# Graph and linear attention kernel: features of the queries in turned layout, heads in pairs, norm factors and one-hots moved

## The chip, the cores and the metric

One core of one Trainium2 chip. The metric is device time in microseconds of one execution of the whole program, the median of the runs. The engines are named as in the profile: PE (TensorE, matrix products; PEld its weight loads), DVE (VectorE), ACT (ScalarE), POOL (GpSimd), SP (SyncE, which here only issues transfers).

## The reference, cut to what matters

Two layers, each of graph attention over 50000 edges, a global mixing and a mixture of experts, work on 3125 nodes of 256 features. The part that the change rewrites is the mixing of the first layer, with 8 heads of D = 32. Here x is the node table after a normalisation:

```python
qkv = (x @ Wqkv.T + bqkv).reshape(B, N, 3, H, D)   # q, k, v; scale = D ** 0.25
v1 = concatenate([ones, v], axis=-1)
qn = normalize(q * scale) * (scale * temperature)
kn = normalize(k) * scale
vN = v1 / N
kv_mod = einsum('bhni,bhnj,bhne->bhije', kn, kn, vN)
kv = einsum('bhnd,bhne->bhde', kn, vN)
vsum = sum(vN, axis=-2)[:, :, None, :]
y = 0.5 * einsum('bhni,bhnj,bhije->bhne', qn, qn, kv_mod) + scale**2 * einsum('bhnd,bhde->bhne', qn, kv) + scale**4 * vsum
y_norm, y = y[..., :1], y[..., 1:]
out = (y / y_norm) @ Wproj.T + bproj               # heads joined
```

So each head needs all products of two of its 32 values, the 32 values, and a one. Products i times i+s are formed for shifts s = 0 to 16 only (the others repeat them): 17 x 32 + 32 + 1 = 577 features (FEAT), in 5 chunks of 128 lanes, of which the last has 65. The sum over nodes of features times values, with weights, is `k.mixed`; a query's output is its features times `k.mixed`.

The second layer's graph attention sums, for every edge, a row of a table with a weight into the edge's target node: twice, once for 4 heads and once for 1.

## The kernel before, in words

The 3125 nodes are 25 tiles of 128 (NT), taken in 5 groups (NG) of 5 (GT). Edges are sorted by target and handled in 112 batches of 4 x 128 edges (BATCH, NB). The stages run one after the other, each a block in which every engine has its own list of instructions and semaphores order them; a barrier stands between stages. Within a list, order is what is written in the code: an instruction that waits holds all behind it on its engine.

**project_first** (L353). Each group is normalised by DVE, turned by PE, copied by ACT into `xT`; then PE multiplies each tile with 1536 columns of weights in three banks (L447), DVE adds the bias to each (L404), ACT copies columns 512 to 768 into `k.node` (L426), SP stores keys and values of the edges and the mixing's keys, values and queries (`mix_qkv`) in DRAM (L375, L376).

**attend_first** (L564). POOL gathers table rows for each batch by indirect DMA (L470); one-hot matrices of the targets are formed by ACT: Abs of the distance of lane and target (L604), then Relu of one minus it (L608). PE, DVE and ACT form scores and weighted sums.

**mix_keys** (L690). For each group SP loads keys and values (L720) into one buffer, after the last values of the group before are formed. DVE squares and sums the keys (L675, L677) and clamps (L748), POOL raises to the power -1/2 (L732), DVE scales the keys twice side by side into `double` (L685), so that a shifted window of it is a rotation. Per tile DVE forms values (L759, L760), copies the 32 plain values of each head into `phi` (L762) and forms all products of a tile in one instruction (L669). The product instruction of a group's fifth tile stands behind the norms of the next group, while POOL works. PE sums features times values (L801, L803), the heads by turns on lanes 0 to 32 and 64 to 96. At the end the sums are turned and scaled into `k.mixed` (L782), 33 columns a head, the first of which is the divisor.

**mix_queries** (L816). The same steps form the queries' features with nodes on the lanes. PE turns every head's 577 features (L1012, L1015), ACT copies them (L957, L961), PE multiplies with `k.mixed` (L1023, L1026), head by head, 128 columns each. The heads' outputs are turned back (L981), DVE divides by the first column (L891, L893), they are turned again (L989), projected (L996) and added to `k.x` (L899, L902). SP loads the queries of a group in one transfer (L865).

**edge_sums** (L2059), run twice. POOL gathers four times 128 rows a batch (L470, up to four batches ahead of DVE's weighting, L2133). DVE forms the one-hots of batch b+1 (`edge_hot`, L477, four instructions at L482), waits for the rows of batch b and weights them, and adds the finished sums of batch b-1 (L538). PE multiplies one-hots and weighted rows (L526), ACT copies the weights (L2120). Beside this each run does a mixing step of the second layer, one node tile in four batches: the first run the keys (L1612 to L1699: PE projects, DVE reduces and centres, ACT squares and takes roots), the second the queries.

Names: `after(eng, sem, v)` waits if v is above zero; `BEHIND` and `BEHIND3` say how many tiles back the last user of a double or triple buffer is; `loop` runs the first pass written out and the rest as a register loop.

## Time and profile before

| what | us |
|---|---|
| median of 3 runs | 4928.79 |
| lowest and highest | 4923.03, 4938.08 |
| the profiled execution's own time | 4916.86 |
| its span | 4915.2 |
| mean granted TensorE clock in it | 0.823 |

The span runs from the first to the last instruction of the program in the profile. Busy times count an engine's own work; waiting, branching and issuing of transfers are not counted. PEclk is the clock that PE was granted, as a share of 2.4 GHz. In the views below, a row's number behind the bar is busy time in us and the mean length of one instruction in ns; then the idle time of the engine just ahead of these instructions and what ended it ("issue": nothing that the profile shows). PE executes each product of 32-bit numbers as two records.

### The profile page before, as it was taken

The page shows a single profiled execution, that of the slowest core. Times are in us where ns is not written, and L with a number is a line of the kernel's source. Part 1 is how long each engine was busy: PE and PEld are TensorE (multiplying, and loading weights), DVE is VectorE, ACT ScalarE, POOL GpSimd, SP SyncE. Part 2 cuts the span into 40 slices and gives each one's busy share as a digit, 9 for nine tenths or more (in the row PEclk, how much of TensorE's full clock was granted, in tenths as well). Part 3 has the DMA queues.
Part 4 walks back from the last instruction along what each step waited for, and adds up shares of the span by engine and source line. Part 5 has one row for each costly group of instructions (what it writes and reads, how often), then busy time and mean ns, then how long its engine had stood idle before and what let it go on. Part 6 is the DMA issues. An engine that isn't in the chain of part 4 may idle for free. (4 is left out here: it accounts for less than half of the span.)

```text
span 4915.2 us, 64463 instructions
## 1 busy us (share of the span) xinstructions
PE 3440.9 (70%) x17517; PEld 2473.4 (50%) x17518; DVE 2552.5 (52%) x4954; ACT 1107.1 (23%) x2378; POOL 1694.3 (34%) x1615
## 2 busy tenths in 40 slices
PE   6877776559997888999957556655554666642793
PEld 2456665227775665777746534443443444432462
DVE  3578877664443211222249966666565555553233
ACT  1244443003333222222217500000100000001231
POOL 1377776120010100000000076666303777753003
PEclk9999999879998998999975578787755677665896
DMA  3466665100002000000014332222254333334113
GB/s 116 144 184 189 193 182 147 32 19 12 6 5 73 0 0 1 1 0 0 0 40 138 102 104 84 85 81 85 64 171 127 94 95 94 95 108 149 59 58 102
DMA packets 196344, 397.94 MB, mean 81 GB/s; under 512 B 35865, under 2 KB 96520, under 8 KB 196232
## 3 DMA queue, kind: packets, MB, share of 16 engines
q0 software_dynamic: 83840, 248.54, 17.8%
q1 hardware_dynamic: 112424, 148.40, 9.3%
q8 instruction: 42, 0.69, 0.1%
q14 instruction: 38, 0.31, 0.0%
HBM read 348.42 MB, written 48.79 MB: 81 GB/s over the span
## 5 line engine op out<-in xcount | busy, mean ns | idle before, releaser
L470 POOL DMA_INDIRECT sums_rows<-z_table,sums_index x896 | 927.6, 1035 | 344.1 <-issue 258.8
L526 PE MATMUL sums_p_sum<-sums_weighted,sums_hot 128*128 128x260 f32 (+1 forms) x1792 | 620.4, 507 | 514.3 <-DVE sums_weighted L2133 451.1
L526 PEld LDWEIGHTS sums_p_sum<-sums_weighted,sums_hot 128*128 128x128 f32 x1792 | 436.7, 253 | 685.6 <-issue 595.1
L470 POOL DMA_INDIRECT attend_first_rows<-kv_table,attend_first_index x448 | 461.4, 1030 | 153.7 <-issue 131.0
L2133 DVE TENSOR_TENSOR sums_weighted<-sums_rows,second_odds 128x1024 f32<-128x1024 f32 x224 | 272.9, 1218 | 135.3 <-DMA sums_rows<-z_table,sums_index 135.2
L515 PE MATMUL attend_first_p_look<-first_node,attend_first_hotT 128*128 x904 | 233.6, 403 | 141.5 <-DVE attend_first_product L635 141.0
L482 DVE TENSOR_SCALAR sums_hot<-kept_lane,edges_rel 128x128 f32<-128x128 f32 x904 | 202.8, 298 | 219.6 <-issue 213.9
L1336 DVE SCALAR_TENSOR_TENSOR experts_y<-experts_pS,experts_gate,experts_y 128x256 f32<-128x256 f32 x200 | 96.8, 484 | 346.9 <-PE experts_pS L1445 346.9
L2023 PE MATMUL odds_banks<-odds_es_parts,odds_hots 128*128 128x100 bf16 (+1 forms) x2688 | 187.5, 234 | 121.3 <-DVE odds_hots L1871 64.0
L515 PEld LDWEIGHTS attend_first_p_look<-first_node,attend_first_hotT 128*128 128x128 f32 x904 | 168.6, 196 | 205.3 <-issue 185.1
L538 DVE TENSOR_TENSOR edges_sums<-edges_sums,sums_p_sum 128x260 f32 (+1 forms) x448 | 188.8, 422 | 85.7 <-PE sums_p_sum L526 52.1
L1374 ACT ACTIVATE experts_act<-experts_pW,experts_offset,experts_scale 128x640 f32<-128x640 f32 x160 | 141.5, 885 | 403.9 <-PE experts_pW L1421 403.9
L526 PE MATMUL attend_first_p_sum<-attend_first_weighted,attend_first_hot 128*128 128x264 f32 x896 | 227.9, 398 | 0.4 <-DVE attend_first_weighted L628 0.4
L2023 PEld LDWEIGHTS odds_banks<-odds_es_parts,odds_hots 128*128 128x128 bf16 x2688 | 152.4, 122 | 140.8 <-DVE odds_hots L1871 64.0
L2120 ACT COPY sums_weighted<-second_odds 128x16 f32 (+3 forms) x224 | 44.3, 198 | 732.8 <-PE sums_p_sum L526 724.6
L1026 PE MATMUL mix_queries_pH<-mix_queries_headT,mixing_mixed 128*33 128x128 f32 x1600 | 202.5, 273 | 0.0
L1421 PE MATMUL experts_pW<-experts_hT,first_experts_w_hidden 128*128 128x320 f32 x640 | 199.3, 471 | 0.0
L801 PE MATMUL mix_keys_long<-mix_keys_phi,mix_keys_vals 128*33 128x512 f32 x400 | 118.5, 690 | 110.2 <-DVE mix_keys_phi L669 110.2
L635 DVE TENSOR_TENSOR attend_first_product<-attend_first_p_look,attend_first_rows 128x1024 f32<-128x1024 f32 x112 | 137.1, 1225 | 88.0 <-DMA attend_first_rows<-kv_table,attend_first_index 73.0
L1421 PE MATMUL experts_pW<-experts_act,first_experts_w_deep 128*128 128x320 f32 x640 | 178.8, 432 | 0.0
L1445 PE MATMUL experts_pS<-first_experts_w_out,experts_act 128*128 128x256 f32 x800 | 178.4, 379 | 0.0
L526 PEld LDWEIGHTS attend_first_p_sum<-attend_first_weighted,attend_first_hot 128*128 128x128 f32 x896 | 161.8, 190 | 30.3 <-DVE attend_first_weighted L628 0.8
(412 smaller groups left out, 6201.0 us busy)
## 6 DMA issues: line engine op xcount, KB each, us to landing
odds_cast<-rows_dram SPq DMA_DIRECT2D x224, 256.0 KB, 3.5
sums_rows<-z_table,sums_index POOLq DMA_INDIRECT x896, 2.8
mix_qkv<-project_first_outs SPq DMA_DIRECT2D x25, 384.0 KB
slots<-route_zeros SPq DMA_DIRECT2D x60, 128.0 KB, 1.7
slot_experts_rows<-slots SPq DMA_DIRECT2D x60, 128.0 KB
results<-slot_experts_y SPq DMA_DIRECT2D x58, 128.0 KB
attend_first_rows<-kv_table,attend_first_index POOLq DMA_INDIRECT x448, 3.7
kv_table<-project_first_outs SPq DMA_DIRECT2D x25, 256.0 KB
```

The source lines that it names most:

```text
L470: pool.indirect_dma_start(t.rows[:, u, m, :], None, table, bass.IndirectOffsetOnAxis(ap=t.index[:, half, at:at + 1], axis=0)).then_inc(s.r ...
L482: ins = dv.tensor_scalar(t.hot[:, u % DEEP, m, :], k.lane[:, :], k.rel[:, bass.ds(b * BATCH + m, 1)], None, ALU.is_equal)
L515: ins = pe.matmul(into[:, m, :], t.hotT[:, u % 2, m, :], node[:, bass.ds(windows[m // SUB], 1), :], start=True, stop=True)
L526: ins = pe.matmul(t.p_sum[:, u % 2 * BP + m, 0:width], t.hot[:, u % DEEP, c, :], t.weighted[:, u % 2, c, 0:width], start=n == 0, stop=n == ...
L538: dv.tensor_tensor(into, into, t.p_sum[:, c:c + 1, 0:width], ALU.add).then_inc(s.added, 1)
L635: dv.tensor_tensor(product[:, :, :], look[:, :, :], t.rows[:, u, :, 0:C], ALU.mult).then_inc(products_ready, 1)
L1026: ins = pe.matmul(to, k.mixed[:, m, h * VW:(h + 1) * VW], headT[:, h % 3, m, :], start=False, stop=m == 3)
L1374: ac.activation(to, pW[n % 2][:, :, 0:HALF], ACT.Relu, bias=offset[:, layer, m * NE + e:m * NE + e + 1], scale=scale[:, layer, m * NE + e: ...
L1421: ins = pe.matmul(pW[n % 2][:, half, 0:HALF], weights[:, e, c, m * P:(m + 1) * P], moving, start=c == 0, stop=c == KC - 1)
L1445: ins = pe.matmul(pS[n % 2][:, 0:C], act[layers - 1][:, e % 2, m, j * P:(j + 1) * P], wo[:, e, m, :], start=m == 0, stop=m == MC - 1)
L2023: ins = pe.matmul(p_es[:, (u // EB) % 2, at:at + NT * H], hots[:, u % 2, m // SUB, 0, m % SUB * P:(m % SUB + 1) * P], es_parts[:, part, :, ...
L2133: dv.tensor_tensor(t.weighted[:, u % 2, :, 0:C].rearrange("p m (h d) -> p m h d", h=H), t.rows[:, u, :, :].rearrange("p m (h d) -> p m h d ...
```

## The change

1. *project_first* gets the factors of both norms. ACT squares the mixing's keys and queries of each tile, DVE sums them by head one tile later (`measure`), and after the last tile clamps, ACT's square root, DVE's reciprocal and the temperature give `k.factor`, kept in SBUF. The sums of squares and the power on POOL go from both mixing stages.
2. *mix_keys* copies the plain values into `phi` on ACT, and DVE forms the fifth tile's products in place. `k.mixed` gets 64 columns a head: 32 of outputs and 32 times the divisor's column.
3. *mix_queries* is written anew. The scaled queries are turned by PE (2 transposes a tile), copied by ACT, and stored twice, one copy below the other, in a DRAM table with one row per head and feature (64 rows a head) and one column per node. From it SP loads for each head 22 blocks of 32 lanes x 640 nodes: the head four times one under the other (`one`), 16 rotations (`many`), and for the last chunk two (`rest`). A ring has room for four heads. DVE multiplies three chunks in one instruction and the last 32 lanes in another, POOL the fourth chunk. PE multiplies the heads in pairs, one to lanes 0 to 63 and one to lanes 64 to 127, 320 columns at a time. Since the divisor stands on 32 lanes beside the output, DVE takes a reciprocal of the whole pair (128 x 640) and multiplies lanes by lanes; the result is already turned for the projection.
4. *edge_sums* takes its one-hots from ACT, in the way of attend_first (`edge_near`).

```diff
+                        if real(n, 1):
+                            measure(n - 1, (j - 1) % GT % 2)
...
                 loop(dv, NG - 1, group)
                 group(NG - 1, True)
+                measure(NT - 1, (GT - 1) % 2)
+                dv.wait_ge(norm2_ready, NT)
+                dv.tensor_scalar(norm2[:, :, 0, :], norm2[:, :, 0, :], 1e-24, ROOT4 ** -2, ALU.max, ALU.mult)
+                dv.tensor_scalar(norm2[:, :, 1, :], norm2[:, :, 1, :], ROOT4 ** 2, 1e-24, ALU.mult, ALU.max).then_inc(clamped, 1)
+                dv.wait_ge(rooted, 1)
+                dv.reciprocal(k.factor[:, :, :, :], root[:, :, :, :]).then_inc(factored, 1)
+                dv.wait_ge(factored, 1)
+                dv.scalar_tensor_tensor(out=k.factor[:, :, 1, :], in0=k.factor[:, :, 1, :], scalar=ROOT4 ** 2,
+                                        in1=spread(temper[:, :], 1, NT), op0=ALU.mult, op1=ALU.mult)
...
                         ac.wait_ge(outs_ready, CH * n + 2)
-                        ac.copy(k.node[:, bass.ds(n, 1), :], outs[:, u:u + 1, 512:768]).then_inc(kept, 1)
+                        ac.copy(k.node[:, bass.ds(n, 1), :], outs[:, u:u + 1, 512:768])
+                        ac.wait_ge(outs_ready, CH * n + CH)
+                        after(ac, norm2_ready, n - BEHIND[j] + 1)
+                        ac.activation(square[:, u, :, :], outs[:, u, 768:W].rearrange("p (w c) -> p w c", w=3)[:, 0:3:2, :],
+                                      ACT.Square).then_inc(squared, 1)
                 loop(ac, NG, group)
+                ac.wait_ge(clamped, 1)
+                ac.activation(root[:, :, :, :], norm2[:, :, :, :], ACT.Sqrt).then_inc(rooted, 1)
...
-def edge_hot(dv, b, u, k, t, s, free):
-    after(dv, free, b - DEEP + 1)
+def edge_near(ac, b, u, k, t, s):
+    after(ac, s.hot_ready, b)
     for m in range(BATCH):
-        ins = dv.tensor_scalar(t.hot[:, u % DEEP, m, :], k.lane[:, :], k.rel[:, bass.ds(b * BATCH + m, 1)], None, ALU.is_equal)
-    ins.then_inc(s.hot_ready, 1)
+        ins = ac.activation(t.distance[:, m, :], k.lane[:, :], ACT.Abs, bias=k.rel[:, bass.ds(b * BATCH + m, 1)], scale=-1.0)
+    ins.then_inc(s.distance_ready, 1)
+    ac.wait_ge(s.distance_ready, b + 1)
+    after(ac, s.summed, b - DEEP + 1)
+    ac.activation(t.hot[:, u % DEEP, :, :], t.distance[:, :, :], ACT.Relu, bias=k.ones[:, 0:1], scale=-1.0).then_inc(s.hot_ready, 1)
...
                 def group(g):
+                    for j in range(GT):
+                        n, u = g * GT + j, BUF3[j]
+                        ac.wait_ge(s.doubled, g + 1)
+                        after(ac, summed, n - BEHIND3[j] + 1)
+                        ac.copy(phi[:, u, :, SHIFTS * D0:FEAT - 1], double[:, j, :, 0:D0]).then_inc(line_ready, 1)
+                loop(ac, NG, group)
...
                     dv.wait_ge(kv_in, 32 * (g + 1))
-                    feature_norms(dv, g, keys, square, norm2, s)
-                    dv.tensor_scalar(norm2[:, :, :], norm2[:, :, :], 1e-24, ROOT4 ** -2, ALU.max, ALU.mult).then_inc(clamped, 1)
-                    if real(g, 1):
-                        feature(g * GT - 1, GT - 1)
-                    dv.wait_ge(factor_ready, g + 1)
                     after(dv, phi_ready, g * GT)
-                    feature_double(dv, g, keys, factor, double, s)
+                    after(dv, line_ready, g * GT)
+                    feature_double(dv, g, keys, k.factor[:, bass.ds(g * GT, GT), 0, :], double, s)
                     for j in range(GT):
                         n, u = g * GT + j, BUF3[j]
                         after(dv, summed, n - BEHIND3[j] + 1)
...
-                        dv.tensor_copy(phi[:, u, :, SHIFTS * D0:FEAT - 1], double[:, j, :, 0:D0]).then_inc(vals_ready, 1)
-                        if j < GT - 1:
-                            feature(n, j)
+                                         k.share[:, bass.ds(n, 1)], None, ALU.mult).then_inc(vals_ready, 1)
+                        feature(n, j)
                 loop(dv, NG, group)
-                feature(NT - 1, GT - 1)
...
+                        dv.tensor_scalar(into[:, :, 0:D0], found[:, :, 1:VW], weight, None, ALU.mult)
+                        ins = dv.tensor_scalar(into[:, :, D0:2 * D0], found[:, :, 0:1].broadcast_to([hi - lo, H0, D0]),
                                                weight, None, ALU.mult)
                     ins.then_inc(kept, 1)
...
+HEAD = 2 * D0
+RING = 4
+LOADS_Q = 22
...
+                    sp.wait_ge(stored, 256 * (g + 1))
+                    for h in range(H0):
+                        n, u = g * H0 + h, h % RING
+                        after(sp, pair_done, n // 2 - 1)
+                        for r in range(4):
+                            sp.dma_start(one[r * D0:(r + 1) * D0, u, :], spots(h, 0, D0, g)).then_inc(unit_in[u], 16)
+                        for c in range(4):
+                            for r in range(4):
+                                sp.dma_start(many[r * D0:(r + 1) * D0, u, c, :], spots(h, 4 * c + r, D0, g)).then_inc(unit_in[u], 16)
+                        sp.dma_start(rest[0:D0, u, :], spots(h, D0 // 2, D0, g)).then_inc(unit_in[u], 16)
+                        sp.dma_start(rest[D0:2 * D0, u, :], spots(h, 0, D0, g)).then_inc(unit_in[u], 16)
+                for g in range(NG):
+                    group(g)
...
+                    for h in range(H0):
+                        u = h % RING
+                        pool.wait_ge(unit_in[u], 16 * LOADS_Q * (2 * g + h // RING + 1))
+                        pool.tensor_tensor(many[:, u, 3, :], many[:, u, 3, :], one[:, u, :], ALU.mult).then_inc(last_ready, 1)
                 loop(pool, NG, group)
...
+                def scale(g, u):
+                    queries = q[:, u, :, :].rearrange("p t (h d) -> p t h d", h=H0)
+                    dv.wait_ge(q_in[u], 16 * (g // 2 + 1))
+                    dv.tensor_tensor(queries, queries, spread(k.factor[:, bass.ds(g * GT, GT), 1, :], 3, D0), ALU.mult).then_inc(scaled, 1)
+                def feature(n, u, g, h):
+                    dv.wait_ge(unit_in[u], 16 * LOADS_Q * (2 * g + h // RING + 1))
+                    dv.tensor_tensor(many[:, u, 0:3, :], many[:, u, 0:3, :], spread(one[:, u, :], 1, 3), ALU.mult).then_inc(most_ready, 1)
+                    dv.tensor_tensor(rest[0:D0, u, :], rest[0:D0, u, :], one[0:D0, u, :], ALU.mult).then_inc(rest_ready, 1)
...
+                def divide(n, m, u):
+                    pair = pH[m % 2][:, :, 0:HALF]
+                    dv.wait_ge(pair_done, n + 1)
+                    dv.reciprocal(recip[:, m % 2, :].rearrange("p (a b) -> p a b", a=2), pair).then_inc(recip_ready, 1)
...
+                    for lo in range(2):
...
+                                               pair[lo * HEAD:lo * HEAD + D0, :, :],
...
+                def group(g, u, last=False):
+                    for h in range(H0):
+                        n = g * H0 + h
+                        feature(n, h % RING, g, h)
+                        if h % 2 == 0 and h > 0:
+                            divide(g * 4 + h // 2 - 1, h // 2 - 1, u)
+                        if h == 0 and real(g, 1):
+                            divide(g * 4 - 1, 3, 1 - u)
+                        if 3 <= h and real(g, 1):
+                            add((g - 1) * GT + h - 3, h - 3)
+                        if h == 1 and not last:
+                            scale(g + 1, 1 - u)
+                scale(0, 0)
+                for g in range(NG):
+                    group(g, g % 2, g == NG - 1)
+                divide(NG * 4 - 1, 3, (NG - 1) % 2)
+                for j in range(GT):
+                    add((NG - 1) * GT + j, j)
...
+                def keep(g):
+                    for j in range(GT):
+                        ac.wait_ge(turned, g * GT + j + 1)
+                        if j == 0:
+                            after(ac, stored, 256 * g)
+                        ac.copy(qT[:, :, j * P:(j + 1) * P], pT[j % 2][:, :, :]).then_inc(kept, 1)
+                    ac.wait_ge(kept, (g + 1) * GT)
+                    for c in range(KC):
+                        for n in range(2):
+                            for h in range(4):
+                                ac.dma_start(spots(4 * c + h, n * D0, D0, g), qT[h * D0:(h + 1) * D0, c, :]).then_inc(stored, 16)
...
+                def pair(n, m):
+                    pe.wait_ge(most_ready, 2 * n + 2)
+                    pe.wait_ge(rest_ready, 2 * n + 2)
+                    pe.wait_ge(last_ready, 2 * n + 2)
+                    after(pe, yT_ready, n - 1)
+                    for half in range(2):
+                        cols = slice(half * HALF, (half + 1) * HALF)
+                        for c in range(FCH):
+                            for h in (2 * m, 2 * m + 1):
+                                u, lanes = h % RING, slice(h % 2 * HEAD, (h % 2 + 1) * HEAD)
+                                if c < FCH - 1:
+                                    ins = pe.matmul(pH[m % 2][lanes, half, 0:HALF], k.mixed[:, c, h * HEAD:(h + 1) * HEAD],
+                                                    many[:, u, c, cols], start=c == 0, stop=False)
...
+                    ins.then_inc(pair_done, 1)
...
+                turn(0, 0)
+                for g in range(NG):
                     for m in range(H0 // 2):
+                        if m == 1 and g + 1 < NG:
+                            turn(g + 1, (g + 1) % 2)
+                        pair(g * 4 + m, m)
+                        if m > 0 and g > 0:
+                            for j in ((0, 1), (2, 3), (4,))[m - 1]:
+                                project((g - 1) * GT + j, j, (g - 1) % 2)
+                for j in range(GT):
+                    project((NG - 1) * GT + j, j, (NG - 1) % 2)
...
+                    pe.wait_ge(s.hot_ready, b + 1)
                     pe.wait_ge(s.weights_ready, b + 1)
             @block.scalar
             def _(ac):
+                edge_near(ac, 0, 0, k, t, s)
                 def slot(b, u, i, windows):
                     after(ac, s.summed, b - 1)
                     ac.copy(t.weighted[:, u % 2, :, C:W], k.odds[:, bass.ds(b * BATCH, BATCH), 0:H]).then_inc(s.weights_ready, 1)
+                    edge_near(ac, b + 1, u + 1, k, t, s)
             @block.vector
             def _(dv):
-                edge_hot(dv, 0, 0, k, t, s, s.summed)
                 def slot(b, u, i, windows):
-                    edge_hot(dv, b + 1, u + 1, k, t, s, s.summed)
                     dv.wait_ge(s.rows_in[u], (i + 1) * 16 * BATCH)
```

## Rows read from the trace of the kernel before

**Rows 1.** Page, part 1: engine, busy us (share of the span), instructions

```profile
PE 3440.9 (70%) x17517; PEld 2473.4 (50%) x17518; DVE 2552.5 (52%) x4954; ACT 1107.1 (23%) x2378; POOL 1694.3 (34%) x1615
```

**Rows 2.** Windows, stage by stage: length, busy times, clock, DMA share, GB/s

```profile
36.90:195.80 158.90, 139.44 (x350) 63.23 (x350) 70.28 (x155) 25.73 (x56) 11.46 (x6) 1.00 0.30 118
195.80:839.70 643.90, 495.60 (x2256) 388.95 (x2256) 506.71 (x672) 305.83 (x796) 475.41 (x476) 0.98 0.65 183
839.70:1087.70 248.00, 131.41 (x830) 50.85 (x830) 166.34 (x139) 0.00 (x0) 51.97 (x10) 0.78 0.09 27
1087.70:1555.40 467.70, 425.64 (x3254) 345.82 (x3254) 187.28 (x180) 165.72 (x300) 34.42 (x9) 0.96 0.03 8
2821.80:3510.00 688.20, 411.18 (x1317) 279.15 (x1318) 452.36 (x1015) 59.68 (x190) 470.30 (x476) 0.80 0.31 89
3750.00:4389.00 639.00, 388.52 (x1046) 268.12 (x1046) 330.38 (x817) 31.16 (x138) 469.38 (x476) 0.70 0.32 92
```

**Rows 3.** Groups by line, DVE in the keys (839.7 to 1087.7)

```profile
L669 DVE TENSOR_TENSOR mix_keys_phi<-mix_keys_double 128x4352 f32<-128x4352 f32 x25 | 117.2, 4686 | 0.0
...
L685 DVE TENSOR_TENSOR mix_keys_double<-mix_keys_kv,mix_keys_factor 128x1280 f32<-128x1280 f32 x10 | 14.5, 1488 | 33.9 <-POOL mix_keys_factor L732 33.9
```

**Rows 4.** The tile kv: squares (min/median/max, first and last start), and waits

```profile
L675 DVE TENSOR_TENSOR mix_keys_square<-mix_keys_kv x5: 1491/1492/1493, 846.1 to 1028.4; 128x1280 f32<-128x1280 f32 x5
...
  DMA mix_keys_kv<-mix_qkv: 33.0, 5
```

**Rows 5.** Groups by line in the first projection (36.9 to 195.8)

```profile
L447 PE MATMUL project_first_pM<-project_first_w,project_first_xT 128*128 128x512 f32 x300 | 131.2, 598 | 0.0
...
L404 DVE TENSOR_TENSOR project_first_outs<-project_first_pM,project_first_bias 128x512 f32<-128x512 f32 x75 | 50.7, 690 | 70.2 <-PE project_first_pM L447 70.0
```

**Rows 6.** Groups by line and form: DVE's reciprocals

```profile
L1112 DVE RECIPROCAL layer_first_rec<-layer_first_den 128x40 f32<-128x40 f32 x5 | 2.0, 403 | 0.2
...
L1312 DVE RECIPROCAL experts_total<-experts_total 128x5 f32<-128x5 f32 x5 | 1.0, 190 | 0.2
```

**Rows 7.** Windows: one tile's sums of the keys after a pause, and without

```profile
895.10:901.00 5.90, 5.74 (x32) 1.95 (x32) 0.03 (x1) 0.00 (x0) 5.90 (x1) 0.71 0.00 0
1063.00:1067.00 4.00, 4.00 (x32) 1.56 (x32) 4.00 (x3) 0.00 (x0) 0.00 (x0) 1.00 0.00 0
```

**Rows 8.** By tile: POOL and DVE instructions beside one another (min/median/max)

```profile
L732 POOL TENSOR_TENSOR mix_keys_factor<-mix_keys_norm,kept_power x5: 6795/11132/11132, 849.4 to 1031.7; 128x40 f32<-128x40 f32 x5
...
L1115 DVE TENSOR_TENSOR layer_first_mean<-edges_sums,layer_first_rec x5: 1492/3189/3427, 1556.3 to 1753.6; 128x1280 f32<-128x1280 f32 x5
...
L1101 POOL TENSOR_TENSOR layer_first_result<-layer_first_mid,layer_first_b x5: 2877/2890/2895, 1582.1 to 1807.9; 128x1280 f32<-128x1280 f32 x5
```

**Rows 9.** Timeline of SP (start, duration), and a window with dense transfers

```profile
1854.69 0.37 SPq L1279 DMA_DIRECT2D experts_wr<-in_w_r_dram  x1
1855.11 0.36 SPq L1280 DMA_DIRECT2D experts_bo<-in_b_o_dram  x1
...
4431.83 46.48 SPq L2359 DMA_DIRECT2D slots<-route_zeros  x60
...
1570.00:1575.00 5.00, 3.85 (x17) 2.59 (x16) 1.27 (x3) 1.08 (x3) 0.68 (x1) 0.91 1.09 384
```

**Rows 10.** Waits in 2821.8 to 3510: total us, times, longest

```profile
DVE sums_mix_total L1624 <- PE sums_mix_banks L1689: 67.4, 25, 3.5
...
POOL sums_rows L470 <- DVE sums_weighted L2133: 39.2, 17, 3.0
...
POOL sums_index L465 <- DVE sums_weighted L2133: 23.1, 20, 1.2
```

**Rows 11.** Groups: one-hots on DVE (2821.8 to 3510), on ACT (195.8 to 839.7)

```profile
L482 DVE TENSOR_SCALAR sums_hot<-kept_lane,edges_rel 128x128 f32<-128x128 f32 x452 | 100.1, 294 | 96.2 <-issue 96.2
...
L604 ACT ACTIVATE attend_first_distance<-kept_lane,edges_rel 128x128 f32<-128x128 f32 x456 | 145.5, 393 | 5.3 <-SPq L123 5.2
...
L608 ACT ACTIVATE attend_first_hot<-attend_first_distance,kept_ones 128x512 f32<-128x512 f32 x114 | 82.3, 722 | 19.0 <-PE attend_first_p_sum L526 14.3
```

More of the change, by code:

```diff
@@ L1032, in _, with turn @@
-                loop(pe, NG, group)
-                turn_back(NT - 1)
-                for i in (GT - 2, GT - 1):
-                    project(NT - GT + i, i % 2)
-                    product(NT - GT + i, i % 2, i)
+                def turn(g, u):
+                    pe.wait_ge(scaled, g + 1)
+                    for j in range(GT):
+                        after(pe, kept, g * GT + j - 1)
+                        for c in range(KC):
+                            ins = pe.transpose(pT[j % 2][:, c, :], q[:, u, j, c * P:(c + 1) * P], k.ident[:, :])
+                        ins.then_inc(turned, 1)
@@ new lines, in project @@
+                def project(n, j, u):
+                    if j == 0:
+                        pe.wait_ge(yT_ready, (n // GT + 1) * 4)
+                    after(pe, part_ready, n - 1)
+                    for c in range(KC):
+                        ins = pe.matmul(pO[j % 2][:, :], yT[:, u, c, j * P:(j + 1) * P], w[:, c, :], start=c == 0, stop=c == KC - 1)
+                    ins.then_inc(projected, 1)
+                def pair(n, m):
[11 more added lines that the diff above has]
+                                                    many[:, u, c, cols], start=c == 0, stop=False)
+                                else:
+                                    ins = pe.matmul(pH[m % 2][lanes, half, 0:HALF], k.mixed[0:FLAST, c, h * HEAD:(h + 1) * HEAD],
+                                                    rest[:, u, cols], start=False, stop=True)
+                    ins.then_inc(pair_done, 1)
```

282 lines of the change are left out of this document (79 added, 203 removed).

## The prediction

> **What bounds the kernel now.** I read the page first [rows 1]: PE, the busiest engine, is busy for 70% of the span, so stages with different limits follow one another. The table by stage [rows 2] gives these limits; the change touches six of them. The first projection (158.9 us) has PE busy for 139. The first attention (643.9) is paced by POOL, busy 475: it issues 448 gathers. The first mixing's keys (248.0) have DVE busy 166 and PE 131, so something waits in turn. Its queries (467.7) are PE's: 425.6 busy at a granted clock of 0.96. The two later edge-sum stages (688.2 and 639.0) have the same POOL work, 470, as the attention.
>
> **Keys, a group of five tiles.** In the groups of this stage [rows 3] DVE's 25 feature products take 4.686 us each, and before the ten doublings it stood 33.9 us for POOL's power. The view of the tile kv [rows 4] shows the other stop: 33.0 us in five waits for the next keys, 6.6 each. A group takes (1028.4 - 846.1) / 4 = 45.6 us. The change takes away squares and norms (two operations of 1280 columns, 1.49 each: 3.1 with the clamp), the wait for POOL (6.8) and the 0.2 that the copy adds to each tile (1.0), and it puts the fifth product behind the last values, where it covers 4.7 of the 6.6. That is 15.6; I take 15.0, since the first tile of a group still waits a little for PE. Four groups give 60, the first (no product was delayed there, only norms and power) 10.2, the end loses 9 x 0.42 = 3.8 for the added halves of the weight scaling (256 columns at 1.04 ns and 0.15, the line through the two lengths in [rows 3]). The line copies go to ScalarE, idle here (0.00 busy, [rows 2]); without that cover they cost the 1.0 per group. **Keys: -67.**
>
> **Projection.** PE's matmuls are the row of 300 [rows 5]; DVE gets one more reduction of 512 columns a tile (about 0.69, as its addition), 0.69 x 25 = 17 beside 70 busy, hidden by PE. ScalarE's square waits for the third addition where the copy waited for the second, and the copies of the next group's turned tiles stand behind it: 0.69 + 0.72 minus slack, 1.2 at each of four boundaries, 5. The end is bare: last square 0.8, reduction 0.7, clamps 0.5, the root 1.8 (1.28 of it a table load, its length wherever the trace has one), then a reciprocal of 400 elements. Reciprocals are dear on DVE [rows 6]: 190 ns for 5 elements, 403 for 40, so 6.1 ns an element: 2.6 us, and 0.4 after it. Some 3 of these 6.8 lie beside the last stores; 4 remain, and about 1 for loading the exponential's table again. One more small load at the start is nothing, behind the weights. **Projection: +10** (bounds +4 and +15).
>
> **Queries, the new chain.** 1. PE. Pairs of heads are written to two halves of the lanes. In the keys, 16 records of 512 and 16 of 65 columns are done in the 4.00 us of a window at clock 1.00 [rows 7], while 16 records of 512 alone on all lanes take 16 x 0.437 = 7.0 [rows 5]: the halves run side by side. A pair is 2 x 5 x 2 matmuls, 40 records of 320 columns: 40 x 0.273 / 2 = 5.4 us warm. Ahead of each pair PE stands over 10 us; after such a pause the same 32 records took 5.9 us at a mean clock of 0.71 [rows 7], partly at 1.2 and partly at 2.4 GHz. I add 2.4: 7.8. 2. DVE. A product of 1280 columns takes 1.488 and one of 4352 takes 4.686 [rows 3], 1.04 ns a column: the 3 x 640 product is 2.16 and the 640 one 0.82, 3.0 a head. A division is a reciprocal of 640 elements, 4.1 by the slope above, and two products of 0.83: 5.9 with its wait. 3. The order of DVE's list. The division of pair p-1 stands ahead of the second head of pair p, and three times in a group an addition waits for a projection that PE has queued behind the pair just formed. So DVE and PE take turns. A group: 8 heads 24.0, 4 divisions 23.5, 5 additions 4.3, less one head hidden under a pair 3.0 (the scaling of the next group is hidden there too); 4 pairs 31.2, three projections 3.6, twelve hand-overs 0.8. That is 84.4.
>
> POOL's product of 640 columns per head (half of 2.89 us, [rows 8]) is hidden by time but not by port. [rows 8] show both directions: POOL's power of 6.8 us took 11.1 beside DVE's product, and DVE's product of 1.49 took up to 3.43 beside a POOL addition. I take 0.5 a head, 4.0: 88.4 a group. The Trainium skill ("SBUF — State Buffer", section "Who interferes with whom") says that a DVE instruction with two SBUF inputs and a GpSimd one that reads SBUF exclude each other, the second blocked until the first ends; the trace agrees. By its full price the 40 heads would give 58 instead of 20, and the sum below would be 38 us later.
>
> SP issues 22 loads a head. Two issues of small loads stand 0.41 us apart [rows 9], so 9.0 a head, 72 a group, below 88: hidden, once the first are in. No transfer of 32 lanes x 2560 bytes is in the trace. By the 384 GB/s of [rows 9] the 82 KB take 0.21 us, less than the issue; the dearest spacing of issues, 46.48 / 60 = 0.77, is the other end. I take 0.41 as the nearest row in kind. The skill (same page, section "Door 1") has transfers to lanes 0 to 31 on half the ports, 189 GB/s: 0.43 us each, and the sum would be 10 us later by it. ScalarE's 16 stores a group (6.6) stand behind its five copies, a group ahead: hidden but for the first.
>
> The stage: until the first loads 18 (queries in 5, half of what the keys load in 6.6, scaling 1.5, turning and copies 3, stores 6.6 and landing 2), two heads 18 + 2, their products 3; group 0 at SP's pace 72; three groups at 88; the last to its fourth pair 74; division, five projections and additions 14. That is 465 against 467.7. **Queries: -3.** The bound that PE was (425.6) goes, and the alternation DVE, PE takes its place.
>
> **Edge sums with keys (688.2).** POOL stood 39.2 + 23.1 = 62.3 us for DVE's weighting [rows 10]; in the attention it never did, at 643.9. DVE's one-hots, 100.1 us in 452 [rows 11], go to ScalarE. One batch's of four hides under the wait for PE (67.4 in 25, [rows 10]), the other three come off the chain: 75 us are free where 62 are wanted, so POOL becomes the bound. **-48.** ScalarE gets 4 x 0.32 + 0.72, about 2.3 us a batch (0.393 each by the row, overlapped; [rows 11]), 260 over 60 busy in 688. Queued behind these are its weight copies and the turned tile that PE's key product needs, both a batch early. **Second edge sums (639.0):** POOL already sets it: -1.
>
> Sum: 10 - 67 - 3 - 48 - 1 = -109. The profiled execution took 4916.9, which gives 4808. The median of the runs shown, 4928.8, stands 12 higher; the forecast for a median is 4820.
>
> **Rivals.** *PE warm, lock cheap.* A pair costs 5.4: the chain is 74, level with SP's 72; stage 411, total 4766. For it: clock 0.96 in the stage now [rows 2]. Against: the pauses of over 10 us before each pair. *PE at 1.2 GHz throughout.* Pairs 10.8: group 102, stage 528, total 4883. For it: 0.70 in the second edge sums, where PE works in short pieces; against: 0.78 in the keys [rows 2]. *The port at its full price.* POOL's 1.45 us fall on DVE's list in every head: group 92, stage 503, total 4858. For it: the 11.1 us of [rows 8]; against: where DVE reads only one operand from SBUF, in the divisions, no row shows POOL held. This is the rule named above ("SBUF — State Buffer") as a case. *ScalarE late in the edge sums.* If the one-hots delay the square, root or turned tile as much as DVE gains, the 48 are gone: 4868. For it: three functions and two handshakes more a batch; against: 10 us of slack a batch. *Slower: the loads pace the stage.* The mechanism is SP's queue, held back by the 16 DMA engines, since 82 KB go to only 32 lanes. At 0.77 a load, 880 loads take 682, and with 43 around them the stage is 725: total 5080. It decides from 0.62 a load ((467.7 + 106 - 30) / 880). Against it: 0.77 was a register loop. That the change does not do what it says is not a case: every removed row is gone by the code.
>
> **Numbers.** Forecast 0.38, PE warm 0.15, PE cold 0.14, port in full 0.10, ScalarE late 0.09, loads 0.09, two of the slow cases together 0.05. The range 4758 to 4900 takes in all but the last two and the edges. About 0.3%, 15 us, can be told from no change. Faster 0.86, same 0.03, slower 0.11.
>
> **What would show it.** Right: keys near 181 us with no factor row and kv waits near 1.5; 640-element reciprocals near 4.1 us; in the queries DVE's additions waiting for PE, SP waiting for pairs, a mean clock near 0.7; POOL's waits for weighting gone at 640. Wrong: SP issuing without a pause with spacing above 0.45, DVE waiting for loads in every group; or reciprocals near 0.8, which would give back 65 us.

## The result and the profile after

The changed kernel's median is 4850.0 us against 4927.0 of the kernel before, measured again beside it: ratio 0.9834, interval 0.9805 to 0.9863, some 77 us less. Its profiled execution took 4855.0 (span 4853.3), 62 less than the profiled span of before, so the sum below is of 62. The stages again, by windows from the first instruction of a stage to the first of the next (columns as in [rows 2]):

```profile
37.10:210.20 173.10, 146.23 (x350) 66.60 (x350) 88.25 (x184) 42.88 (x83) 11.45 (x6) 0.95 0.28 109
210.20:864.50 654.30, 505.10 (x2256) 399.66 (x2256) 506.86 (x672) 308.16 (x797) 486.29 (x477) 0.96 0.63 180
864.50:1041.60 177.10, 119.87 (x830) 47.95 (x830) 148.40 (x108) 9.19 (x25) 0.61 (x4) 0.88 0.12 37
1041.60:1514.40 472.80, 191.73 (x950) 104.11 (x950) 280.02 (x195) 8.53 (x25) 95.13 (x41) 0.67 0.62 175
...
2787.80:3450.60 662.80, 413.62 (x1322) 280.57 (x1322) 364.35 (x565) 271.08 (x755) 500.33 (x476) 0.85 0.32 92
3686.50:4327.00 640.50, 391.12 (x1046) 267.97 (x1046) 233.42 (x365) 249.16 (x703) 472.79 (x476) 0.73 0.32 92
```

Before's stages have to be cut by the same rule: there the attention starts at 196.7, and the edge sums with keys are

```profile
2821.70:3514.50 692.80, 413.61 (x1322) 280.50 (x1322) 453.21 (x1017) 59.73 (x190) 470.30 (x476) 0.79 0.31 88
```

Then the stages changed by: projection +13, attention +11, keys -71, queries +5, edge sums with keys -30, second edge sums +2; the first experts, which the change does not touch, +6, the rest +2. In the queries PE is busy 192 of 473 where it was busy 426, DVE 280, and no engine's busy time fills the stage.

What they wait for, in the groups by line of that stage (busy, mean ns, idle before):

```profile
L1000 PE MATMUL mix_queries_pH<-mix_queries_many,mixing_mixed 128*64 128x320 f32 x640 | 134.0, 577 | 262.2 <-DVE mix_queries_rest L906 262.2
...
L905 DVE TENSOR_TENSOR mix_queries_many<-mix_queries_many,mix_queries_one 128x1920 f32<-128x1920 f32 x40 | 87.1, 2177 | 70.0 <-DMA mix_queries_rest<-turned_q 69.8
L911 DVE RECIPROCAL mix_queries_recip<-mix_queries_pH 128x640 f32<-128x640 f32 x20 | 82.9, 4147 | 2.8 <-PE mix_queries_pH L1003 2.6
L906 DVE TENSOR_TENSOR mix_queries_rest<-mix_queries_rest,mix_queries_one 32x640 f32<-32x640 f32 x40 | 53.7, 1343 | 0.0
...
L922 DVE TENSOR_TENSOR mix_queries_part<-mix_queries_pO,mix_queries_bias 128x256 f32<-128x256 f32 x25 | 10.6, 425 | 110.4 <-PE mix_queries_pO L986 110.1
```

DVE stands 110 us for PE's projections and 70 for loads (24.3 of it before the first head), PE 262 for DVE. The reciprocals of 640 elements take 4.15 us. SP's own timeline from the first loads on (start, duration, what):

```profile
1064.25 7.38 SPq L877 DMA_DIRECT2D mix_queries_many<-turned_q  x16
```

Sixteen issues in 7.38 us, each 0.42 long, start (7.38 - 0.42) / 15 = 0.464 apart. Eight heads of 22 take 82 us, and the 880 of the stage 408 of the 419 between the first issue and the last. So SP hardly pauses, although DVE and PE visibly take turns. This is one of the signs that the prediction named for being wrong: spacing above 0.45 without a pause.

### The profile page after: what moved, and what is told of

Same layout as the page of the kernel before. It is cut to its first block and busy times, and to the rows that moved or that the text cites. A ratio compares the mean times of both kernels' runs of the same rounds, so it can differ in the third digit from the quotient of the medians.

```text
span 4853.3 us, 60494 instructions
## 1 busy us (share of the span) xinstructions
PE 3221.1 (66%) x15213; PEld 2249.8 (46%) x15214; DVE 2461.7 (51%) x4063; ACT 1406.9 (29%) x3286; POOL 1748.1 (36%) x1642
## 5 line engine op out<-in xcount | busy, mean ns | idle before, releaser
L498 POOL DMA_INDIRECT sums_rows<-z_table,sums_index x896 | 950.3, 1061 | 309.7 <-issue 263.0
L557 PE MATMUL sums_p_sum<-sums_weighted,sums_hot 128*128 128x260 f32 (+1 forms) x1792 | 608.3, 499 | 484.5 <-DVE sums_weighted L2119 306.5
L1000 PE MATMUL mix_queries_pH<-mix_queries_many,mixing_mixed 128*64 128x320 f32 x640 | 134.0, 577 | 262.2 <-DVE mix_queries_rest L906 262.2
L510 ACT ACTIVATE sums_distance<-kept_lane,edges_rel 128x128 f32<-128x128 f32 x904 | 288.3, 389 | 2.6 <-PEq L123 1.7
L891 POOL TENSOR_TENSOR mix_queries_many<-mix_queries_many,mix_queries_one 128x640 f32<-128x640 f32 x40 | 92.9, 2323 | 348.5 <-DMA mix_queries_rest<-turned_q 348.5
L1000 PEld LDWEIGHTS mix_queries_pH<-mix_queries_many,mixing_mixed 128*64 128x64 f32 x640 | 64.5, 183 | 322.9 <-DVE mix_queries_many L905 162.2
```

The source lines that it names most:

```text
L498: pool.indirect_dma_start(t.rows[:, u, m, :], None, table, bass.IndirectOffsetOnAxis(ap=t.index[:, half, at:at + 1], axis=0)).then_inc(s.r ...
L510: ins = ac.activation(t.distance[:, m, :], k.lane[:, :], ACT.Abs, bias=k.rel[:, bass.ds(b * BATCH + m, 1)], scale=-1.0)
L557: ins = pe.matmul(t.p_sum[:, u % 2 * BP + m, 0:width], t.hot[:, u % DEEP, c, :], t.weighted[:, u % 2, c, 0:width], start=n == 0, stop=n == ...
L1000: ins = pe.matmul(pH[m % 2][lanes, half, 0:HALF], k.mixed[:, c, h * HEAD:(h + 1) * HEAD], many[:, u, c, cols], start=c == 0, stop=False)
```

## Experiments

Each is the changed kernel with one edit, if nothing else is said. Queries' stages are windows cut as above; of after it is 472.8.

**1. Is it SP's queue or the turns of DVE and PE?** Three single edits and one pair.

```diff
-                        for c in range(4):
+                        for c in range(2):
                             for r in range(4):
                                 sp.dma_start(many[r * D0:(r + 1) * D0, u, c, :], spots(h, 4 * c + r, D0, g))
...
+                        for c in (2, 3):
+                            for r in range(4):
+                                ac.dma_start(many[r * D0:(r + 1) * D0, u, c, :], spots(h, 4 * c + r, D0, g))
```

> The changed kernel with 8 of each head's 22 loads (those of the third and fourth chunk) issued on ScalarE's queue instead of SP's. Theory S (SP's issues pace the queries: 880 loads spaced 0.465 us make 409 of the stage's 473 us): SP issues 14 a head, 260 us in all, and the stage becomes what DVE and PE take by turns. The trace has DVE waiting 70 us for loads, some 24 of it before the first, so about 45 us go: stage near 428, kernel 45 below the changed kernel. Theory A (the turn-taking of DVE and PE sets the pace, as forecast, 88 us a group): no change within 10 us. Theory D (the 16 DMA engines hold SP's issues back, as all loads go to 32 lanes): no change either, and the spacing on both queues grows to about 0.6.

```diff
-                    dv.reciprocal(recip[:, m % 2, :].rearrange("p (a b) -> p a b", a=2), pair)
+                    dv.tensor_copy(recip[:, m % 2, :].rearrange("p (a b) -> p a b", a=2), pair)
```

> The changed kernel with a plain copy in place of the 20 reciprocals of 128 x 640 (the division is left out, the copy is about 0.83 us instead of 4.15, so 66 us of DVE work go). Theory S (SP's issues pace the stage): at most 5 us less, all at the end of the stage; DVE's wait for loads grows by what it saved. Theory A (turns of DVE and PE, each division on the chain): 3.3 us for each of 4 divisions in 5 groups, 60 us less. Theory D (DMA engines hold the issues back): as S.

Both together:

> Both edits: loads on two queues and a copy in place of each reciprocal. Theory S: with the queue out of the way the divisions are on the chain, so 45 from the split and about 60 from the divisions, 100 to 110 us below the changed kernel; the two together give more than the sum of each alone. Theory A: 60, all from the divisions. Theory D: below 10.

```diff
-                        if h % 2 == 0 and h > 0:
+                        if h % 2 == 1 and h > 1:
                             divide(g * 4 + h // 2 - 1, h // 2 - 1, u)
...
-                        if 3 <= h and real(g, 1):
-                            add((g - 1) * GT + h - 3, h - 3)
+                        if h in (5, 7) and real(g, 1):
+                            for j in ((0, 1), (2, 3))[h // 2 - 2]:
+                                add((g - 1) * GT + j, j)
+                        if h == 1 and real(g, 2):
+                            add((g - 1) * GT - 1, GT - 1)
```

> The changed kernel with DVE's list in another order and nothing left out: the division of pair p-1 stands behind both heads of pair p instead of between them, so that PE multiplies pair p beside it, and the additions of a projected tile stand one pair later. Theory S: SP's 22 issues a head remain, so no change within 8 us and DVE waits longer for loads. Theory A: the chain of a group falls from 88 to about 60, so the stage would fall to SP's pace of 82 a group, 30 us less. Theory D: no change.

Measured, as medians against 4850.0: q_split 4847.2, q_norec 4846.6, q_order 4848.8, and q_split_norec 4780.4 (ratios to before 0.9835 [0.9814, 0.9855], 0.9843 [0.9826, 0.9861], 0.9848 [0.9832, 0.9865], 0.9718 [0.9694, 0.9742]). The stage of q_split, by its window:

```profile
1044.00:1516.90 472.90, 195.15 (x950) 105.65 (x950) 284.48 (x195) 8.54 (x25) 91.94 (x41) 0.67 0.71 175
```

and DVE's waits there (total, times, longest):

```profile
DVE mix_queries_part L922 <- PE mix_queries_pO L999: 113.6, 15, 9.5
...
DVE mix_queries_many L905 <- DMA mix_queries_rest<-turned_q: 35.8, 5, 25.3
```

The waits for loads fell from 69.8 us to 46.4 (35.8, and 10.6 more in a row of their own), 25.3 of it before the first head, and nothing was won. Windows from one group's first product to the next's show why. First the second and the fourth group of q_split, then the same two of the changed kernel:

```profile
1150.20:1238.40 88.20, 42.97 (x220) 22.85 (x216) 56.70 (x39) 1.67 (x5) 22.30 (x10) 0.72 0.82 201
1327.20:1415.90 88.70, 38.97 (x190) 20.97 (x190) 57.70 (x40) 1.67 (x5) 16.81 (x8) 0.67 0.73 178
```

```profile
1158.30:1249.50 91.20, 39.34 (x210) 21.23 (x206) 57.63 (x40) 1.67 (x5) 21.69 (x9) 0.72 0.69 193
1333.40:1416.40 83.00, 37.64 (x190) 20.29 (x190) 53.42 (x41) 1.67 (x5) 14.25 (x8) 0.69 0.64 187
```

The five groups take 73, 88, 89, 89 and 74 us in q_split, and 84, 91, 84, 83 and 71 in the changed kernel. The second queue made the first two groups 14 us shorter, where the loads had been late. In the third and fourth group DVE waits for loads for 0.1 us, so the turns fill them, and together they are 11 us longer than in the changed kernel. The product of 32 lanes (L906) takes 11.8 us a group there instead of 8.5, so more of them run beside POOL's; that the times of the loads shift POOL's products is read from this and was not tried by itself.

The window of q_norec's stage:

```profile
1035.30:1501.10 465.80, 188.58 (x950) 102.56 (x950) 228.53 (x195) 8.54 (x25) 117.11 (x41) 0.68 0.65 177
```

and DVE's wait for loads:

```profile
DVE mix_queries_many L905 <- DMA mix_queries_rest<-turned_q: 117.1, 24, 24.2
```

DVE worked 51 us less and waited 47 longer for loads: SP's queue fills the stage. Both edits together, in q_split_norec:

```profile
1020.50:1430.20 409.70, 191.97 (x950) 104.99 (x950) 209.82 (x195) 8.53 (x25) 91.58 (x41) 0.70 0.84 202
```

That is 63 less where the parts gave 0 and 7. No theory holds for all four runs. S missed on q_split, and its 100 to 110 for the pair was too much (70 measured), though it had said that the pair gives more than the sum of its parts. A missed on q_norec and q_order; its 60 for the pair lies near the 70, but it put them all on the divisions, which alone gave 3. D missed on the pair. What fits all four is two bounds of nearly one size that lay over each other, SP's issues (82 us a group) and the turns (83 to 89).

**2. Both bounds off, with nothing left out.** q_split_order has the loads of q_split and the list of q_order.

> The changed kernel with both edits that did nothing alone (stage 472.9 with the loads on two queues, 468.7 with DVE's other order, 472.7 without either). Theory E (two bounds of the same size stand over the queries, SP's issues at 82 us a group and the turns of DVE and PE at 82 to 84, so each edit alone uncovers the other): now neither is left, and the stage is DVE's own work (306 us busy in the run with the other order) plus 22 before the first load and 30 at the end, 350 to 375; the kernel 100 to 120 below the changed one. Rival D (the 16 DMA engines, busy 0.71 to 0.84 with loads on two queues, hold the transfers): 83 MB at the 240 GB/s that 202 GB/s at a share of 0.84 extrapolates to, 345 in all, so the same stage but DVE waiting for loads. Rival G (the other order does not break the turns): as the split with cheap divisions had it, no more than 10.

Measured 4757.1 (0.9666 [0.9644, 0.9688]), 93 below the changed kernel; the edits alone gave 3 and 1, neither clear of noise. This is the fastest version here with the whole computation in it.

```profile
1036.00:1413.80 377.80, 189.47 (x950) 104.16 (x950) 298.27 (x195) 8.53 (x25) 114.78 (x41) 0.72 0.89 219
```

Taking both bounds off gives what neither edit gave, and rival G falls. But theory E's sizes were a little high: the stage is 3 us above its range, and the kernel gained 93 where E had 100 to 120. E and rival D are not told apart. DVE is busy for 298 of the 378 us, and it also waits for loads (40.0 and 25.1 us in two rows, 25.3 of them before the first head); the DMA engines are busy for 0.89 of the stage, and transfers land after 5.2 us where they took 2.1.

**3. Fewer issues instead of a second queue.** The joined load to 128 lanes, with the old order (q_merged) and the new (q_merged_order):

```diff
-                            for r in range(4):
-                                sp.dma_start(many[r * D0:(r + 1) * D0, u, c, :], spots(h, 4 * c + r, D0, g))
+                            sp.dma_start(many[:, u, c, :], four(h, 4 * c, 1, g))
...
+            return bass.AP(tensor=ap.tensor, offset=ap.offset, ap=[[step * ROWS, 4], [ROWS, D0], [1, GN]])
```

> The changed kernel with the same bytes in fewer, wider transfers: the four blocks of a chunk become one transfer to 128 lanes whose source rows overlap, so SP issues 7 a head instead of 22 on its one queue. Theory E: SP's pace falls to a third, the turns of DVE and PE remain: stage 465 to 475, kernel within 10 us of the changed one. If the number of issues were all that counts, 45 to 100 less. Rival D: the transfers reach four times the lanes, so the share of the DMA engines falls below 0.62.

> Seven loads a head on SP and DVE's other order. Theory E: stage 350 to 375, DVE (306 busy) the bound; kernel 100 to 120 below the changed kernel. If the order's gain needs ScalarE's queue as well (SP late by its waits for pairs), about 400.

Both were far slower, 5117.2 (1.039 [1.0361, 1.0419]) and 5118.9 (1.0406 [1.0382, 1.0431]), and no theory had it; of rival D the sign came, a share below 0.62, but it had named no such time. The window of q_merged's stage:

```profile
1036.20:1782.30 746.10, 191.38 (x950) 104.11 (x950) 311.98 (x195) 8.53 (x25) 142.36 (x41) 0.61 0.31 111
```

its main queue in the same stretch (packets, MB, share of 16 engines):

```profile
q1 hardware_dynamic: 30672, 72.49, 26.2%
```

and its joined loads by tile (min/median/max ns of an issue):

```profile
L880 SPq DMA_DIRECT2D mix_queries_many<-turned_q x160: 508/3095/7597, 1057.3 to 1737.3; - x160
```

An issue holds SP for 3.1 us, and this queue keeps the engines busy for only 0.26 of the time (0.31 with the other queues). That would fit four of the sixteen carrying these transfers, and four is the outermost dimension of their source. q_wide_order joins the other way, with 32 outermost:

```diff
-                            for r in range(4):
-                                sp.dma_start(many[r * D0:(r + 1) * D0, u, c, :], spots(h, 4 * c + r, D0, g))
+                            sp.dma_start(many[r * D0:(r + 1) * D0, u, :, :], four(h, r, g))
...
+            return bass.AP(tensor=ap.tensor, offset=ap.offset, ap=[[ROWS, D0], [4 * ROWS, 4], [1, GN]])
```

> DVE's other order, and the loads of the four chunks joined the other way: one transfer fills the same 32 lanes of all four chunks (32 lanes x 4 x 640), so SP issues 10 a head, all on its own queue. The joined transfers to 128 lanes had kept only 0.26 of the 16 DMA engines busy and made the stage 746. Theory H (a transfer is dealt out to the engines by its outermost dimension, 4 there, 32 here): all engines carry it, and the stage is 365 to 385, as with two queues (377.8), the kernel 90 to 110 below the changed one. Theory I (any transfer of 320 KB is slow on one queue, whatever its shape): stage near 700, kernel 220 above. If issues still count, the queue's gain from 14 to 10 issues shows as another 5 to 10 us.

Measured 4780.2 (0.9704 [0.9674, 0.9733]). The same three views:

```profile
1037.80:1433.10 395.30, 187.40 (x950) 102.44 (x950) 287.99 (x195) 8.54 (x25) 107.05 (x41) 0.71 0.96 209
```

```profile
q1 hardware_dynamic: 34992, 72.51, 87.0%
```

```profile
L880 SPq DMA_DIRECT2D mix_queries_many<-turned_q x160: 316/423/822, 1058.8 to 1392.6; - x160
```

Theory I falls and theory H holds in kind: the same bytes in as large transfers now keep the engines busy, and an issue is 0.42 again. The two forms differ in a second thing, the lanes that a transfer fills (128 and 32), so the order of the source's dimensions is the likely cause and not the only one left. The sizes were too good: the stage is 10 us above H's range, and the kernel gained 70 where H had 90 to 110. The engines are the bound (0.96 busy for 209 GB/s, where the 22 smaller transfers a head reached 219 at 0.89 over two queues). Whether two queues or smaller transfers make that difference was not tried.

**4. The edge sums: why 30 and not 48.** n_near is the kernel before with `edge_near` in place of `edge_hot` and nothing else.

> The kernel before with only the one-hots of the later edge sums moved to ScalarE. The stage of four heads took 692.7 before and 662.8 after the whole change. Theory P (POOL is the bound once its waits for the weighting are gone, but its gathers take longer, 1079 ns instead of 1027, because more of them fall beside DVE's weighting): this part alone gives all of it, stage 661 to 664, gathers 1.07 to 1.09 us on average, kernel 25 to 30 below before. Theory Q (the longer gathers come from the rest of the change, another place of the tables in memory or the like): stage 640, gathers near 1.03, kernel 45 to 50 below.

Measured 4898.6 (0.9948 [0.9933, 0.9964]), 26 below before. Its edge sums with keys take 659.1 us (2838.7 to 3497.8). Its gathers there, then those of before and of the changed kernel:

```profile
L470 POOL DMA_INDIRECT sums_rows<-z_table,sums_index x448 | 490.0, 1094 | 154.2 <-issue 131.1 <-POOL sums_index L465 22.7 <-DVE sums_weighted L2139 0.3
```

```profile
L470 POOL DMA_INDIRECT sums_rows<-z_table,sums_index x448 | 464.1, 1036 | 189.9 <-issue 127.7 <-DVE sums_weighted L2133 39.2 <-POOL sums_index L465 22.7
```

```profile
L498 POOL DMA_INDIRECT sums_rows<-z_table,sums_index x448 | 483.2, 1079 | 154.2 <-issue 130.8 <-POOL sums_index L493 22.8 <-DVE sums_weighted L2119 0.3
```

POOL's 62.3 us of waits for the weighting [rows 10] have shrunk to 0.3, and its gathers take 1094 ns each instead of 1036. So this part alone gives the gain and the loss, as theory P has it, and theory Q falls. What stretches them, s_one tells:

```diff
-                    dv.tensor_tensor(t.weighted[...], t.rows[...], spread(k.odds[...], 3, C // H), ALU.mult)
+                    dv.tensor_scalar(t.weighted[:, u % 2, :, 0:C], t.rows[:, u, :, :], 1.0, None, ALU.mult)
```

> The changed kernel with the weighting of both later edge sums replaced by a one-input instruction of the same 1024 columns (the rows are multiplied by 1.0, the edge weights are left out of the sums; the copies of the weights themselves stay). Theory P (the gathers are long because DVE's weighting reads two operands from SBUF: 105 gathers that fall mostly beside one are 0.50 us longer each, those beside no DVE instruction 0.005): if the new instruction leaves POOL alone, gathers fall from 1.079 to about 0.96 us and the stage of four heads from 663 to about 610; if it is a short one of 0.6 us that still excludes POOL, to about 1.01 and 630. Theory R (the gathers are long because of their own transfers, whatever DVE does): 1.07 as before, stage 655 to 663.

Measured 4768.6 (0.9691 [0.9666, 0.9715]), 81 below the changed kernel. The edge sums with keys took 616.3, 46 less, and the second ones 613.5, 27 less. Two groups of the first, by line:

```profile
L498 POOL DMA_INDIRECT sums_rows<-z_table,sums_index x448 | 444.7, 993 | 154.2 <-issue 131.2 <-POOL sums_index L493 22.8 <-DMA sums_rows<-z_table,sums_index 0.3
...
L2119 DVE TENSOR_SCALAR sums_weighted<-sums_rows 128x1024 f32<-128x1024 f32 x112 | 78.3, 699 | 202.1 <-DMA sums_rows<-z_table,sums_index 129.2 <-issue 73.0
```

With a weighting of 0.70 us in place of 1.23 that reads one operand, gathers fall to 0.993: theory P, between its two cases. Theory R falls. How much of it is the shorter instruction and how much the missing operand stays open, as both went together. The Trainium skill ("SBUF — State Buffer", section "Who interferes with whom") has a DVE instruction with two SBUF inputs contend with GpSimd's reads, and infers from this that a `tensor_tensor` leaves the writing of descriptors alone. The first half agrees with these rows. On the second they show that a `tensor_tensor` is not free for a gather: the gathers got longer where their waits for the weighting went. Whether it holds them at the reading of their indices, which lie in SBUF, or at the writing of descriptors, no run here separates.

**5. The keys.** k_late puts the fifth tile's product back behind the wait for the next keys.

```diff
+                    if real(g, 1):
+                        feature(g * GT - 1, GT - 1)
                     after(dv, phi_ready, g * GT)
...
-                        feature(n, j)
+                        if j < GT - 1:
+                            feature(n, j)
```

> The changed kernel with one part of the keys undone: the product of a group's fifth tile stands behind the wait for the next group's keys again (the norm factors still come from the projection). Theory: the product then no longer covers the load of the next keys, 4.7 us at each of four boundaries, so the stage of the keys grows from 177 to 196 and the kernel by 19. If the load has other cover, nothing.

The keys took 193.2 instead of 177.1, 16 us more. DVE's waits for the keys were 15.8 us in the changed kernel and are 34.1 here, in two rows, as the first group still waits at the doubling and the four others at the product:

```profile
DVE mix_keys_double L698 <- DMA mix_keys_kv<-mix_qkv: 15.8, 5, 7.2
```

```profile
DVE mix_keys_phi L690 <- DMA mix_keys_kv<-mix_qkv: 26.6, 4, 6.8
DVE mix_keys_double L698 <- DMA mix_keys_kv<-mix_qkv: 7.5, 1, 7.5
```

The kernel measured 4861.7 (0.988 [0.9858, 0.9903]), 12 more, which at the width of these intervals can't be told from 16, and hardly from nothing; the stage shows it, the median does not.

## Why the prediction came out as it did

The total lay within the range, 30 us above the forecast, on the side of less gain. Stage by stage the miss is larger: -62 measured between the two profiled executions, -109 forecast. Of these 47, 18 are the edge sums with keys, 17 the attention and the experts, which were not in the sum, and 8 the queries. That the medians lie only 30 off is chance in part, since the profiled execution of before was 10 us below its median and that of the changed kernel 5 above.

- **Keys** (-67): -71. No POOL factor is left, and the wait for the keys fell from 33.0 [rows 4] to 15.8. k_late bears out the cover of the load: 18.3 us of waits over four boundaries, 4.6 each where 4.7 stood, of which the stage shows 4.0.
- **Queries** (-3): +5, near in size, yet one step failed. The chain was priced well: a reciprocal 4.15 (4.1), a pair on PE 7.8 on average, 7.0 to 8.6 (7.8), and the stretching of DVE's list by POOL's product 0.53 a head (0.5), seen in L906's mean of 1.343. It is no small charge on every head: 16 of the 40 take 2.15, the others 0.81. The three full groups of q_split, where loads hardly hold DVE, take 88 to 89 (88.4). What failed is "72 a group, below 88: hidden". The spacing of small loads is 0.464, not the 0.41 read off two issues, whose starts in [rows 9] are in fact 0.42 apart; SP's queue needs 82. It made the first group 84 where 72 stood, and kept DVE waiting for loads 32 us in that group and 8 in the next; the next three took 91, 84 and 83 where 88 stood. That these errors nearly cancel is luck. The rival of the loads had the mechanism right, but its price (0.77) and its deciding point (0.62) wrong. Forecast of the stage and forecast of what an edit to it would give are two things: by the working on record q_order should have given 30 us, and its stage gave 4.
- **Edge sums with keys** (-48): -30. The mechanism was right: POOL's waits are gone and it is the bound. Missized was the bound itself, taken as 640 from the attention; it is 663. 448 gathers that are (1079 - 1036) ns longer, as the groups of after and of before have them, are 19 us, and the 28 copies of indices on POOL take 17.1 us where they took 6.2, 11 more. With these, 62 us of waits gone leave 32, near the 30. The prediction priced DVE and POOL beside each other in the queries and put the same at nothing here. Why the index copies grew in the changed kernel and not in n_near (6.5) stays open.
- **Second edge sums** (-1): +2, nothing.
- **Projection** (+10): +13. The end after the last tile went as written down (root 1.8 with its table load, reciprocal 2.65). The clock did not. A middle stretch in the changed kernel, and the same stretch of q_split_norec, whose projection is the same code:

```profile
90.00:120.00 30.00, 28.32 (x70) 12.95 (x69) 16.83 (x36) 7.58 (x16) 1.17 (x1) 0.94 0.28 110
```

```profile
90.00:120.00 30.00, 28.28 (x74) 12.83 (x73) 17.14 (x37) 7.88 (x16) 1.17 (x1) 1.00 0.31 123
```

  Seventy records against 74 in the same 28.3 us of PE's busy time, at a granted clock of 0.94 and 1.00. Over the eleven profiles with this code the projection took 165.7 to 173.6 us, five of them within 0.2 of 165.8 and four from 173.2 on, that is +6 to +14 over before. The +10 lies in the middle of this by luck: nothing in the sum was about the clock.
- **Not in the sum:** the attention, +11 in the profiled execution. It is the same code in every kernel here and took 637 to 659 in their profiles (657 in n_near, whose first stages are those of before), so this is spread between executions. The 643 of before was one draw of it; the spread alone covers the 15 us between the 62 of the profiled executions and the 77 of the medians. The experts' +6 appears in n_near too (635.9 against 630.4), so the changes to projection and mixing don't make it; with a single profile of the kernel before, its cause stays open.
- **Slips in the working** that don't move the forecast: loads of 0.43 us instead of 0.41 would add 4 us to the sum and not 10, since only ten heads go at SP's pace in it; and POOL's 1.45 us in every head make a group 96 and not 92, as the rival's own stage of 503 has it.

## What to carry to other kernels

When two chains come out near each other, as 72 and 88 us a group did here (82, and 83 to 89, measured), treat both as the bound: price each from a dense series of its own instructions, not from two of them, and expect a single edit to give little until its partner is made. When a wait of POOL is removed, its work does not simply close up: the gathers that now fall beside DVE's products of two SBUF operands get longer, and the bound must be read with that included. And when small transfers are joined to save issues, look at the share of the DMA engines afterwards, which here went from 0.26 to 0.87 with the order of the dimensions and the lanes that go with it.

## What the hardware showed that was not expected

- Transfers of 320 KB whose source has 4 as its outermost dimension kept the 16 DMA engines busy for 0.26 and held SP 3.1 us an issue (111 GB/s over the stage); with 32 outermost, 0.87 and 0.42 us (209 GB/s).
- Rows of 2560 bytes to 32 lanes, with the few other transfers of the stage, moved at 209 GB/s with the DMA engines 0.96 busy and at 219 with 0.89 over two queues, far from the 384 of [rows 9].
- DVE and POOL exclude each other by turns: POOL's product of 640 columns takes 1.54 us alone and 3.50 beside DVE's, and DVE's of 32 lanes 0.81 alone and 2.15 behind POOL's.
